# Scores of an attention in 32-row tiles of TensorE's array, from unpadded keys, two banks at a time

## The chip, the cores and the metric

One Trainium2 chip; the same program runs on all 8 cores, each on one sequence of a batch of 8, with no exchange between cores. The metric is the device time of the slowest core in microseconds. The profile is one execution, taken on the slowest core.

## The reference, cut to what matters

Each core computes four layers on x (256 rows of 128): a first cross attention with 16 heads, a mixture of 8 experts, a second cross attention, and a chain of six attention nodes. The change touches the last two. Both have 8 heads of 16 numbers:

```python
# second cross attention: y is the context, 512 rows
weight = softmax(einsum("bhqd,bhkd->bhqk", q, k) / sqrt(16))
out = einsum("bhqk,bhkd->bhqd", weight, v) @ Wo + bo

# six nodes, one after the other; nodes[-1] is the layer's input
for c in range(6):
    nsrc = min(c + 1, 5); s = c - nsrc
    q = ew[c, 0] * (nodes[c - 1] @ We[eq] + be[eq])
    k = ew[c, 1] * (nodes[s] @ We[ek] + be[ek])
    v = ew[c, 2] * (nodes[s + nsrc // 2] @ We[ev] + be[ev])
    nodes[c] = act_w[c] * mha(q, k, v) + q          # softmax over 256 keys
out = layernorm(nodes[5]) * g + b
x = x + tanh(g_ffn[1]) * out
```

Node c needs all of node c - 1 as its queries, so the nodes cannot overlap except between the two halves of their 128 rows.

## The kernel before

The kernel writes the instructions of each engine in order by hand, with semaphores between them (`wait_ge` waits until a semaphore has reached a number). Nothing reorders them: what is late on an engine holds up all that stands behind it there. Tensors live in SBUF; `ps` is PSUM with its 8 banks.

The second attention is round 0, the nodes are rounds 1 to 6. A **step** i is one half t = i % 2 (128 query rows) of round r = i // 2, so there are 14 steps. A step has **units**, one bank of 512 scores each: 8 units of one head with 512 keys in round 0, 4 units of two heads with 256 keys in the rounds after. A unit passes through `r_scores` (TensorE), `r_row_max` (VectorE, L1552), `r_exp` (ScalarE, L1198), `turn` (TensorE, four transposes, L885) and a copy into `r_probs` by VectorE (even units, L1558) or ScalarE (odd units, L1204). Then follow `r_values` in two halves (L910, products in column tiles, 32 columns wide, of the array), `inverses` (L920, the transposed inverse sums that VectorE makes in `widen`, L1579 and L1580), VectorE's `normalize` (L1592), and `output` (L930). `node_out` (ScalarE, L1216) writes the node; `queries` (L848), `q_lo_rows` (ScalarE, L1184) and `q_stack` (VectorE, L1544) prepare the next queries. A product in plain float32 counts as two passes in the trace, one in float32r as one.

A head has 16 numbers; a strip of 32 rows holds the high and the low part of its queries. `qs` holds four heads in its 128 rows. To make the scores of one head with all 128 rows of the array, the keys come from `kpad`, where the 32 rows of that head are filled and the other 96 are zero. kpad takes 128 x 8192 numbers and is cleared by one memset on GpSimd (L471). It is filled, for round 0, by ScalarE (L1171, eight copies among the experts) and GpSimd (L478, eight), for round 1 by `first_key` instructions of ScalarE (L1257) and VectorE (L1660), sixteen each of 32 rows, and for the later rounds by GpSimd's `key_pads` (L502) out of `k_hi` and `k_lo` (the keys' high and low parts).

In the rounds the scores alternate between banks 0 and 1. Unit u of a step may be made once the exponentials of the unit two places before are done. TensorE's order for step i is: turn(i-1, 2), scores(i, 0), turn(i-1, 3), scores(i, 1), values, inverses, values of step i-1, scores(i, 2), output(i-1), turn(i, 0), scores(i, 3), queries(i+1), turn(i, 1), and in each second step node_keys (L951) and node_values (L963). ScalarE's order is: copy of unit 3 of step i-1, exponentials 0 and 1, node_out(i-1), exponentials 2, q_lo_rows(i+1), copy of unit 1, exponentials 3. VectorE's is: copy of unit 2 of step i-1, maximum 0, widen(i-1), maximum 1, inverse(i-1), normalize(i-1), maxima 2 and 3, copy of unit 0, q_stack(i+1).

Ahead of the second attention, the layer norm of `xs` is applied by VectorE's two instructions of L1299 into `xn`; TensorE transposes them (L525). On GpSimd the memsets of kpad and n_v stand right behind the inverse deviation `rstd` (L409) for which those instructions wait.

## Time and profile before

| | us |
|---|---|
| median of 3 runs | 299.98 |
| range of the runs | 296.49 to 300.62 |
| span of the profiled execution | 297.4 |
| spans of the 8 cores in it | 286.2 to 297.4 |

| engine | busy us | share of the span |
|---|---|---|
| TensorE, matmuls | 255.0 | 86% |
| TensorE, weight loads (beside the matmuls) | 193.1 | 65% |
| VectorE | 206.7 | 69% |
| ScalarE | 180.2 | 61% |
| GpSimd | 94.2 | 32% |

The stages on the profiled core: first attention to about 114 us, experts to about 159, second attention to about 190, node rounds to the end. In the timelines a row is a group of like instructions: its start and length in us, engine (PE is TensorE, PEld its weight loads, DVE VectorE, ACT ScalarE, POOL GpSimd), line, what it writes and reads. The end of a matmul is modelled and includes its way through the array, so groups overlap; starts are what to compare.

### The profile page before, as it was taken

To read this page: it belongs to the slowest core of one execution; us is meant where nothing else is said; L and a number is where in the kernel's file an instruction comes from. 1 tells how busy PE (TensorE), PEld (TensorE's weight loads), DVE (VectorE), ACT (ScalarE), POOL (GpSimd) and SP (SyncE) were. 2 spreads that over 40 slices of the span, in tenths; PEclk is the share of its full clock that TensorE was granted. 3 is DMA by queue.
4 is the path that set the end of the run, shared out by engine and by line. 5 is a ranking of instruction groups with operands and counts; after the bars stand their busy time and mean duration, and the time that the engine had idled before them with its cause. 6 is when DMAs were issued, how large, how long until landed. Compare 5 with 4: busy or idle time off the path is not lost.

```text
span 297.4 us, 5894 instructions; the slowest of 8 cores (286.2 to 297.4 us)
## 1 busy us (share of the span) xinstructions
PE 255.0 (86%) x2041; PEld 193.1 (65%) x2041; DVE 206.7 (69%) x490; ACT 180.2 (61%) x507; POOL 94.2 (32%) x149
## 2 busy tenths in 40 slices
PE   2579899999999997299998798749898989898981
PEld 0133465666667565189997586539797979797860
DVE  0265268877855675989575777687878787878854
ACT  2130467666646433146894866577888888888860
POOL 1057750341000014799601000100707070707001
PEclk9999999999979999569999999957999999999996
DMA  7994000000007069400000000000000000000000
GB/s 124 229 257 105 0 0 4 0 2 0 0 2 278 8 207 445 169 1 0 2 0 3 0 2 0 3 0 2 2 0 3 1 2 2 0 3 2 0 2 19
DMA packets 2924, 14.01 MB, mean 47 GB/s; under 512 B 496, under 2 KB 752, under 8 KB 2512
## 3 DMA queue, kind: packets, MB, share of 16 engines
q1 hardware_dynamic: 2896, 13.64, 15.2%
q8 instruction: 17, 0.28, 0.4%
q14 instruction: 11, 0.09, 0.1%
HBM read 13.51 MB, written 0.13 MB: 46 GB/s over the span
## 4 chain that ended last, share of the span: by engine, by line
PE 71%; DVE 12%; ACT 5%; DMA 4%; issue 4%; POOL 2%; SPq 1%; POOLq 0%; DVEq 0%; ACTq 0%
PE ps L873 9%; PE ps L885 9%; PE ps L677 6%; PE ps L910 6%; PE ps L660 6%; PE ps L649 5%; DMA probs<-in_up 4%; PE ps L781 4%; DVE xn L1299 3%; PE ps L762 3%; DVE r_nm L1552 2%; PE ps L588 2%; DVE w L1558 2%; PE ps L951 1%; DVE parts L1565 1%
## 5 line engine op out<-in xcount | busy, mean ns | idle before, releaser
L1198 ACT ACTIVATE pq<-ps,r_nm 128x256 f32<-128x256 f32 (+1 forms) x112 | 56.0, 511 | 4.9 <-DVE r_nm L1552 3.3
L873 PE MATMUL ps<-kpad,parts 128*128 128x256 f32 (+1 forms) x224 | 47.1, 331 | 4.6 <-DVE kpad L1660 2.4
L1552 DVE TENSOR_REDUCE r_nm<-ps 128x2 f32<-128x512 f32 (+1 forms) x64 | 43.5, 684 | 9.5 <-PE ps L873 9.2
L885 PE MATMUL ps<-cst,pq 128*128 128x128 f32 x256 | 39.7, 279 | 6.2 <-DVE w L1558 5.2
L1088 ACT ACTIVATE pq<-ps,nm 128x508 f32<-128x508 f32 x32 | 22.0, 687 | 30.1 <-DVE nm L1381 30.0
L873 PEld LDWEIGHTS ps<-kpad,parts 128*128 128x128 f32 x224 | 32.3, 199 | 7.8 <-issue 7.5
L885 PEld LDWEIGHTS ps<-cst,pq 128*128 128x128 f32 x256 | 29.4, 143 | 11.7 <-issue 6.1
L502 POOL TENSOR_SCALAR kpad<-k_hi 32x256 fp32r<-32x256 f32 x40 | 16.1, 403 | 45.0 <-ACT k_hi L1225 42.2
L1204 ACT COPY w<-ps 128x512 f32<-128x512 f32 x32 | 18.9, 589 | 11.4 <-PE ps L885 10.8
L1558 DVE COPY w<-ps 128x512 f32<-128x512 f32 x32 | 21.9, 685 | 3.5 <-PE ps L885 3.5
L1198 ACT ACTIVATION_READ_ACCUMULATOR pq<-ps,r_nm 128x1 f32 x112 | 23.2, 207 | 0.0
L660 PE MATMUL ps<-cst,pq 128*128 128x128 f32 x128 | 21.2, 290 | 0.8 <-ACT pq L1088 0.8
L1381 DVE TENSOR_REDUCE nm<-ps 128x1 f32<-128x508 f32 x32 | 21.6, 675 | 0.0
L677 PE MATMUL ps<-probs,v 128*64 128x256 f32 x128 | 20.7, 410 | 0.0
L660 PEld LDWEIGHTS ps<-cst,pq 128*128 128x128 f32 x128 | 15.2, 150 | 7.4 <-issue 4.1
L465 POOL TENSOR_SCALAR a_wide<-a_inv 128x256 f32<-128x256 f32 x8 | 3.2, 404 | 52.6 <-DVE a_inv L1395 52.6
L502 POOL TENSOR_SCALAR kpad<-parts 32x256 fp32r<-32x256 f32 x40 | 15.9, 398 | 5.3 <-DVE parts L1565 2.5
L781 PE MATMUL ps<-w,pq 128*128 128x128 f32 x128 | 17.0, 280 | 0.0
L649 PE MATMUL ps<-k_st,q_hi 128*128 128x512 f32 x32 | 16.5, 514 | 0.0
L1380 DVE COPY pi<-ps 128x4 f32<-128x4 f32 x32 | 4.9, 154 | 16.6 <-PE ps L649 16.4
L1389 DVE COPY probs<-ps 128x512 f32<-128x512 f32 x16 | 11.0, 688 | 7.8 <-PE ps L660 7.6
L781 PEld LDWEIGHTS ps<-w,pq 128*128 128x128 f32 x128 | 16.1, 198 | 0.0
(229 smaller groups left out, 547.5 us busy)
## 6 DMA issues: line engine op xcount, KB each, us to landing
raw<-in_raw SPq DMA_DIRECT2D x1, 3840.0 KB, 18.8
w<-in_w1T SPq DMA_DIRECT2D x1, 2048.0 KB, 7.8
w<-in_w2T SPq DMA_DIRECT2D x1, 2048.0 KB, 8.9
probs<-in_up SPq DMA_DIRECT2D x2, 512.0 KB, 12.8
cst<-in_cst SPq DMA_DIRECT2D x1, 524.0 KB, 10.5
w_qo<-in_w_qo SPq DMA_DIRECT2D x2, 256.0 KB, 11.1
w_qo<-in_w_qo SPq DMA_DIRECT2D x1, 512.0 KB, 13.9
w_kvc<-in_w_kv SPq DMA_DIRECT2D x2, 192.0 KB, 9.6
```

The costliest lines, as they stand in the source:

```text
L502: g.tensor_scalar(kpad[rows, c % 2, part, n, :], src[rows, n // 4, :].bitcast(F32), 1.0, 0.0, ALU.mult, ALU.add).then_inc(Z[pads], 1)
L649: last = mm(ps[:, w % 2, :], q[:, h, 128 * t:128 * t + 128], k_st[:, h, :], start=(n == 0), stop=(n == 1))
L660: last = pe.transpose(ps[:, 2 + w % 2, 128 * k:128 * k + 128], pq[:, w % 4, 128 * k:128 * k + 128], ident)
L677: last = mm(ps[64 * s:64 * s + 64, bank, 0:N], v0[:, k, 64 * h:64 * h + 64], probs[:, h % 4, N * k:N * k + N], start=(k == 0), stop=(k == ...
L781: last = mm(ps[:, 4 + e % 4, c0:c0 + 128], hs[:, n % 3, h, 128 * t:128 * t + 128], w2T[:, c, :], start=(c % 4 == 0 and t == 0), stop=(c % ...
L873: last = mm(ps[:, score_bank(i, u), nk * n:nk * n + nk], qs[:, g, 128 * t:128 * t + 128], all_keys(r, part, 4 * g + j), start=(part == 0), ...
L885: last = pe.transpose(ps[:, 2 + u % 2, 128 * n:128 * n + 128], pq[:, at % 4, 128 * n:128 * n + 128], ident)
L1088: a.activation(pq[:, w % 4, 0:SM], ps[:, w % 2, 0:SM], ACT.Exp, bias=nm[:, t, h:h + 1], accum_out=a_sum[:, t, h:h + 1]).then_inc(Z["a_exp" ...
L1198: last = a.activation(pq[:, place % 4, nk * n:nk * n + nk], ps[:, score_bank(i, u), nk * n:nk * n + nk], ACT.Exp, bias=r_nm[:, t, h:h + 1] ...
L1381: v.tensor_reduce(nm[:, t, h:h + 1], ps[:, w % 2, 0:SM], AX.X, ALU.max, negate=True).then_inc(Z["a_max"], 1)
L1552: v.tensor_reduce(r_nm[:, t, 4 * g + at[0]:4 * g + at[-1] + 1], ps[:, score_bank(i, u), :].rearrange("p (n k) -> p n k", n=len(at)), AX.X, ...
L1558: v.tensor_copy(r_probs[:, i % TT, 512 * u:512 * u + 512], ps[:, 2 + u % 2, :]).then_inc(Z["copied_even"], 1)
```

## The change

The scores are made in tiles of 32 rows of the array (`tile_position=(32 * j, 0)`): a matmul reads 32 rows of queries and the 32 rows of its head's keys, straight from `c_k` (round 0) or `k_hi` and `k_lo` (later rounds, now with two buffers each). kpad is gone, with its memset, its copies and `key_pads`; the first keys are made by four instructions of 128 rows on each of ScalarE and VectorE. In the rounds a unit now holds heads u and u + 4, and two units are made in one block whose matmuls alternate between two tiles of rows and two banks. The order around these blocks on TensorE is new; the orders of ScalarE and VectorE in the rounds are not. In round 0 a unit is made alone, as before.

```diff
 def of_unit(r, u):
-    per = H1 // UNITS[r]
-    return u * per // 4, [u * per % 4 + j for j in range(per)]
+    return [u] if r == 0 else [u, u + H1 // 2]
...
             pool.wait_ge(Z["pv_pair"], PAIRS)
-            g.memset(kpad[:, :, :, :, :].bitcast(F32), 0.0)
             g.memset(n_v[:, :, :, :, :], 0.0).then_inc(Z["zeroed"], 1)
...
-            for c in range(1, NODES):
-                key_pads(c)
...
-            def r_scores(i, u):
+            def r_scores(i, us):
...
+                for u in us:
+                    pe.wait_ge(Z["qs_done"], 2 * i + of_unit(r, u)[-1] // 4 + 1)
-                free = before(i) + u - (3 if r == 0 else 2) + 1
+                free = before(i) + us[-1] - (3 if r == 0 else 2) + 1
                 if free > 0:
                     pe.wait_ge(Z["r_exp_done"], free)
...
+                for n in range(len(of_unit(r, us[0]))):
                     for part in range(2):
-                        last = mm(ps[:, score_bank(i, u), nk * n:nk * n + nk], qs[:, g, 128 * t:128 * t + 128],
-                                  all_keys(r, part, 4 * g + j), start=(part == 0), stop=(part == 1))
+                        for u in us:
+                            g, j = divmod(of_unit(r, u)[n], 4)
+                            rows = slice(32 * j, 32 * j + 32)
+                            keys_of = c_k[rows, part, g, :] if r == 0 else (k_hi, k_lo)[part][rows, (r - 1) % 2, g, :]
+                            last[u] = mm(ps[:, score_bank(i, u), nk * n:nk * n + nk], qs[rows, g, 128 * t:128 * t + 128], keys_of,
+                                         start=(part == 0), stop=(part == 1), tile_position=(32 * j, 0))
...
                 if i > TT:
                     turn(i - 1, 2)
-                r_scores(i, 0)
+                    turn(i - 1, 3)
+                r_scores(i, [0, 1])
                 if i > TT:
-                    turn(i - 1, 3)
-                r_scores(i, 1)
-                if i > TT:
+                    own_rows(i - 1)
+                    inverses(i - 1)
                     r_values(i - 1, 0)
-                    inverses(i - 1)
                     r_values(i - 1, 1)
-                r_scores(i, 2)
-                if i > TT:
                     output(i - 1)
                 turn(i, 0)
-                r_scores(i, 3)
+                r_scores(i, [2, 3])
...
-                if n >= CHUNKS // 2 - H1:
...
-                    a.copy(kpad[rows, 0, :, h, :], c_k[rows, 0, h // 4, :].bitcast(F32).rearrange("p (h s) -> p h s", h=2)).then_inc(Z["kc_pads_a"], 1)
...
-            for m in range(12):
-                first_key_lo(m)
+            for t in range(TT):
+                first_key_lo(t)
```

TensorE before, one step of the rounds (L885 is a turn, L873 one unit of scores, L900 and L930 the node's own rows and the output product, L910 values, L920 the inverse sums):

```order
L885 MATMUL ps<-cst,pq 128x128 x4
L873 MATMUL ps<-kpad,parts 128x256 x4
L885 MATMUL ps<-cst,pq 128x128 x4
L873 MATMUL ps<-kpad,parts 128x256 x4
L900 MATMUL ps<-outT,f_o 128x128
L910 MATMUL ps<-w,n_v 32x128 x8
L920 MATMUL ps<-cst,r_wide 128x128
L910 MATMUL ps<-w,n_v 32x128 x8
L873 MATMUL ps<-kpad,parts 128x256 x4
L930 MATMUL ps<-r_ctx,f_o 128x128
L885 MATMUL ps<-cst,pq 128x128 x4
L873 MATMUL ps<-kpad,parts 128x256 x4
```

TensorE at the same place now (L858 is the turn, L845 the scores with the high and the low part of the keys, two units in four rows, L869 and L908 own rows and output, L888 values, L898 the inverse sums):

```order
L858 MATMUL ps<-cst,pq 128x128 x8
L845 MATMUL ps<-k_hi,parts 128x256 x2
L845 MATMUL ps<-k_lo,parts 128x256 x2
L845 MATMUL ps<-k_hi,parts 128x256 x2
L845 MATMUL ps<-k_lo,parts 128x256 x2
L869 MATMUL ps<-outT,f_o 128x128
L898 MATMUL ps<-cst,r_wide 128x128
L888 MATMUL ps<-w,n_v 32x128 x16
L908 MATMUL ps<-r_ctx,f_o 128x128
L858 MATMUL ps<-cst,pq 128x128 x4
L845 MATMUL ps<-k_hi,parts 128x256 x2
L845 MATMUL ps<-k_lo,parts 128x256 x2
```

Both turns stand ahead of both units of scores, the inverse sums ahead of all values, and unit 2's scores moved from ahead of the output product to behind the next turn.

GpSimd before, behind the first attention (L409 makes rstd, L478 fills kpad for round 0, L484 and L485 scale weights):

```order
L409 TENSOR_TENSOR rstd<-var_e,cst 128x2
L471 MEMSET kpad 128x8192
L472 MEMSET n_v 128x1024
L478 TENSOR_SCALAR kpad<-c_k 32x2x256 x8
L484 TENSOR_SCALAR f_o<-raw,cst 128x128
L485 TENSOR_SCALAR f_o<-raw,cst 128x128
```

GpSimd at the same place now (L406 makes rstd):

```order
L406 TENSOR_TENSOR rstd<-var_e,cst 128x2
L467 MEMSET n_v 128x1024
L471 TENSOR_SCALAR f_o<-raw,cst 128x128
L472 TENSOR_SCALAR f_o<-raw,cst 128x128
L471 TENSOR_SCALAR f_o<-raw,cst 128x128
```

One memset and the fill of kpad are gone; the rest moved up.

## Rows read from the trace of the kernel before

**Rows 1.** The page, its chain that ended last: shares of the span by engine

```profile
PE 71%; DVE 12%; ACT 5%; DMA 4%; issue 4%; POOL 2%; SPq 1%; POOLq 0%; DVEq 0%; ACTq 0%
```

**Rows 2.** Stretches: us, busy of PE, PEld, DVE, ACT, POOL, then clock, DMA, GB/s

```profile
160.00:190.30 30.30, 26.02 (x295) 19.95 (x293) 21.48 (x55) 20.21 (x54) 1.73 (x3) 1.00 0.00 1
190.30:202.00 11.70, 6.03 (x28) 5.12 (x29) 8.71 (x26) 8.33 (x25) 0.56 (x1) 0.65 0.00 1
...
242.86:257.67 14.81, 13.98 (x155) 12.20 (x155) 12.05 (x29) 12.56 (x46) 6.46 (x17) 1.00 0.01 1
```

**Rows 3.** Timeline of ScalarE in the rounds: start us, length us, line, operation

```profile
206.51 0.22 ACT L1198 ACTIVATION_READ_ACCUMULATOR pq<-ps,r_nm 128x1 f32 x1
...
243.66 0.23 ACT L1198 ACTIVATION_READ_ACCUMULATOR pq<-ps,r_nm 128x1 f32 x1
...
248.13 0.47 ACT L1198 ACTIVATE pq<-ps,r_nm 128x256 f32<-128x256 f32 x1
...
251.01 0.24 ACT L1198 ACTIVATION_READ_ACCUMULATOR pq<-ps,r_nm 128x1 f32 x1
...
287.55 0.23 ACT L1198 ACTIVATION_READ_ACCUMULATOR pq<-ps,r_nm 128x1 f32 x1
```

**Rows 4.** Timeline of TensorE in one step of the rounds

```profile
243.94 0.66 PE L885 MATMUL ps<-cst,pq 128*128 128x128 f32 x4
244.35 0.71 PE L873 MATMUL ps<-kpad,parts 128*128 128x256 f32 x4
...
245.79 0.33 PE L920 MATMUL ps<-cst,r_wide 128*128 128x128 f32 x1
246.05 0.65 PE L910 MATMUL ps<-w,n_v 128*32 128x128 f32 x16
246.62 0.74 PE L873 MATMUL ps<-kpad,parts 128*128 128x256 f32 x4
247.20 0.40 PE L930 MATMUL ps<-r_ctx,f_o 128*128 128x128 f32 x2
247.44 0.60 PE L885 MATMUL ps<-cst,pq 128*128 128x128 f32 x4
```

**Rows 5.** Timeline of TensorE in the second attention, a turn and a values block

```profile
185.34 0.60 PE L885 MATMUL ps<-cst,pq 128*128 128x128 f32 x4
185.87 1.08 PE L910 MATMUL ps<-w,c_v 128*32 128x128 f32 x32
```

**Rows 6.** Timeline of VectorE in two steps of the rounds

```profile
244.13 0.68 DVE L1552 TENSOR_REDUCE r_nm<-ps 128x2 f32<-128x512 f32 x1
244.73 0.19 DVE L1579 RECIPROCAL r_inv<-r_sum 128x8 f32<-128x8 f32 x1
...
246.76 0.29 DVE L1592 TENSOR_TENSOR r_ctx<-ps,rsum 128x128 f32<-128x128 f32 x1 [0.31 <-PE ps L910]
247.40 0.69 DVE L1552 TENSOR_REDUCE r_nm<-ps 128x2 f32<-128x512 f32 x1 [0.35 <-PE ps L873]
...
252.39 0.19 DVE L1579 RECIPROCAL r_inv<-r_sum 128x8 f32<-128x8 f32 x1
252.61 0.23 DVE L1580 COPY r_wide<-r_inv 128x128 f32<-128x128 f32 x1
```

**Rows 7.** Timeline of TensorE's weight loads: scores behind the column-tiled values

```profile
246.62 0.53 PEld L873 LDWEIGHTS ps<-kpad,parts 128*128 128x128 f32 x4 [0.20 <-issue]
```

**Rows 8.** Timelines of GpSimd and VectorE behind the first attention

```profile
116.37 6.92 POOL L471 MEMSET kpad<- 128x8192 f32 x1
123.24 0.95 POOL L472 MEMSET n_v<- 128x1024 f32 x1
...
116.46 7.87 DVE L1299 TENSOR_SCALAR xn<-xs,mv,rstd 128x128 f32<-128x128 f32 x2 [0.84 <-POOL rstd L409]
```

**Rows 9.** Timeline of TensorE among the experts and in the first step of round 1

```profile
153.68 0.98 PE L762 MATMUL ps<-x_parts,parts 128*128 128x256 f32 x6 [0.46 <-DVE pq L1476]
...
200.95 1.19 PE L873 MATMUL ps<-kpad,parts 128*128 128x256 f32 x4 [2.42 <-DVE kpad L1660]
```

More of the change, by code:

```diff
@@ L1671, in _ @@
                     widen(i - 1)
-                else:
-                    for m in range(12, len(FIRST_KEYS)):
-                        first_key_lo(m)
                 r_row_max(i, 1)
```

141 lines of the change are left out of this document (56 added, 85 removed).

## The prediction, made before the changed kernel had run

> **What bounds the kernel now.** I read the chain of waits first. TensorE holds 71% of it, VectorE 12% and ScalarE 5% [rows 1], so a change to TensorE's work has to be read inside the stages that this change touches. The busy times by stretch give those stages [rows 2]. In the second attention (160.0 to 190.3 us) TensorE is busy 26.02 us of 30.30, VectorE 21.48, ScalarE 20.21. At the entry to the node rounds (190.3 to 202.0) nobody is full and TensorE's granted clock averages 0.65. In one steady round, two steps long (242.86 to 257.67), TensorE is busy 13.98 of 14.81 us at a clock of 1.00, ScalarE 12.56, VectorE 12.05. So ScalarE would stop a round at 12.56 even if TensorE became free.
>
> That TensorE is nearly full says only that its line of work is well packed today. The packing rests on order, and the change rewrites the order, so I then read one step instruction by instruction on three engines.
>
> In the text A is the moment at which ScalarE has finished the exponentials of a step's last unit. For the step that ends there A = 243.66 + 0.23 = 243.89 us, for the next one 251.01 + 0.24 = 251.25: one step is 7.36 us. From step 2 (A = 206.51 + 0.22 = 206.73) to step 13 (287.55 + 0.23 = 287.78) there are 11 steps in 81.05 us, 7.37 each [rows 3]. Five numbers of a step matter: unit 0's scores of step i are made before A (their bank is free once unit 2 has been exponentiated). The turn of unit 3 starts at A + 0.05 and unit 1's scores at A + 0.46; the transposed inverse sums start at A + 1.90; the scores of unit 2 at A + 2.73; and the output product at A + 3.31 [rows 4]. The exponentials of unit 2 start at A + 4.24 and the step closes 3.12 us later [rows 3].
>
> **The change in the node rounds.** Now both score units 0 and 1 are one block that wants both banks, so it stands behind the exponentials of unit 3 (A) and the turn of unit 3. The scores of units 2 and 3 are one block behind the output product and turn(i, 0). Nothing on ScalarE or VectorE is reordered. I walk one step with the durations of the steady round; offsets are from A.
>
> - turn 3 starts at 0.05. The next group in another array mode starts 0.53 after a turn starts (185.34 to 185.87, [rows 5]), against 0.41 to a group in the same mode (243.94 to 244.35, [rows 4]): the scores start at 0.58.
> - From a score group's start to VectorE's maximum is 246.62 to 247.40, 0.78 [rows 4, 6]: the maximum of unit 0 starts at 1.36. I give the paired block the time of one unit, two tiles running side by side.
> - VectorE's next instruction starts 0.60 after a maximum (244.13 to 244.73), and reciprocal plus widening copy take 0.45 (252.39 to 252.61 + 0.23) [rows 6]. The sums are ready at 2.41. Here is the first new wait: TensorE has long done own_rows and now idles for the sums, with the whole values block queued behind; before, the first half of the values stood ahead of them.
> - 0.05 to the transposition of the sums, 0.26 to the values (245.79 to 246.05, [rows 4]): 2.72. The values are now 16 products in one block, 32 passes, which take 1.08 [rows 5], and 0.06 until VectorE multiplies (246.05 + 0.65 to 246.76, [rows 4, 6]): 3.86.
> - 0.29 + 0.05 for the multiplication: the output product starts at 4.20, against 3.31 now. 0.24 to turn(i, 0) (247.20 to 247.44, [rows 4]), 0.53 to the score block of units 2 and 3: 4.97, against 2.73 now. Its wait for unit 1's exponentials costs nothing: that unit's maximum starts at 2.41, they start 0.73 later and take twice 0.47 or so, about 4.1.
> - 0.78 to the maximum (5.75), 0.73 to the exponentials of unit 2 (247.40 to 248.13, [rows 3, 6]): 6.48. Behind them ScalarE still has q_lo_rows, the copy and unit 3: 3.12 as now [rows 3]. The step closes at 9.60.
>
> So a step takes **9.60 us in place of 7.37**: 11 steps, 11 x 2.23 = +24.5 us. TensorE does less work in it, and waits more: the shorter work is off the path, and the later start of two score blocks is on it. The additional work of every second step (node_keys and node_values on TensorE, key_lo on VectorE) falls into the wait before the next turn of unit 2 and adds nothing. Step 13 drops q_lo_rows before and after alike. After the last A the same instructions end the kernel; I count 0.
>
> The price of the paired block is not in the trace. Bounds: nothing beyond one unit's time (taken, since the 32 passes of the column-tiled values take 1.08 us together, so that different tiles of this array do overlap [rows 5]), or a full second group, 246.62 to 247.20, 0.58 [rows 4], twice a step: +12.8 us over 11 steps.
>
> The change of array mode: the walk holds 0.12 for it (0.53 against 0.41). Bounds: 0, and 0.20, the time for which the weight loader stands still when the scores follow the column-tiled values [rows 7]. The Trainium skill (TensorEngine Tiling (Array Packing), "Key Properties") says that a change of the tiling mode, other than a change of tile, drains TensorE; and that different tiles can load weights and multiply in parallel. By the first the change pays at every border of a score block, by the second the pair is worth its name. The trace agrees with the first in those 0.20 us.
>
> **The change in the second attention.** Here a unit is one head, so two matmuls use the same tile and nothing runs side by side; each of the 16 units now stands between two changes of mode. TensorE is the fullest engine in this stretch, so 32 x 0.12 = +3.8 us (0 to 32 x 0.20 = 6.4).
>
> **What is removed.**
> - The memset of kpad runs on GpSimd from 116.37 for 6.92 us and n_v's behind it for 0.95; VectorE's two xn instructions start at 116.46 and take 7.87, ending as the memsets do [rows 8]. TensorE waits for them. With kpad's memset gone VectorE waits for n_v's alone: **-6.9 us**, all of it on the path. The Trainium skill (SBUF — State Buffer, "Terms") says that VectorE and GpSimd contend for one pair of ports that is held for a whole instruction and that the loser is blocked fully. The trace agrees: 7.87 us for two instructions.
> - ScalarE's eight kpad copies among the experts leave one visible wait of TensorE, 0.46 us [rows 9]: -0.5. GpSimd's copies of c_k lie beside other work: 0; the cover is the expert stage itself.
> - The first keys: 16 instructions on each of ScalarE and VectorE become 4 and 4. TensorE waited 2.42 us for the last of them [rows 9]. But its block now also waits for all keys at once and then for unit 1's exponentials. Between 0 and 2.4 I take -0.7, since most of the wait is refilled by these.
> - The per-round key_pads on GpSimd: hidden now, 0; the cover is a whole round.
>
> **Sum**, against the profiled execution's 297.4: 297.4 + 24.5 + 3.8 - 6.9 - 0.5 - 0.7 = 317.6. The median of the runs, 299.98, is 2.6 above that span, so the forecast is **320 us**.
>
> **Rivals.**
> - *Faster, chance 0.07.* TensorE is the bound and the order costs nothing. Each step saves up to 2 x 0.58, ScalarE stops it at 12.56 / 2 = 6.28, so 11 x 1.09 = 12.0, less the 4.3 net of the rest: 297.4 - 12.0 - 4.3 + 2.6 = 284 us. For it: TensorE's 13.98 of 14.81. Against: the walk, in which each link is a wait written in the code. It decides from a step of 7.37 + 4.3 / 11 = 7.76 us downwards.
> - *Within 2%, chance 0.06.* Steps between about 7.2 and 8.3 us, the rest's gain eating the loss: some 300 us. It needs a link of the walk of over 1.3 us to be hidden; I find none.
> - *The pair runs one after the other, chance 0.10.* The loads of both tiles have 128 columns each as now, and if they share one path the block is twice as long: 320 + 12.8 = 333 us.
> - *The clock falls in the rounds, chance 0.20.* TensorE would idle at least 2.6 us of 9.60 in a step (9.60 less 13.98 / 2). At the entry to the rounds, where it is busy 6.03 of 11.70, the clock averages 0.65 of 2.4 GHz, so 1.2 GHz for most of it [rows 2]. TensorE's links in the walk sum to 4.26 us; half as much again is 2.1 a step, 23 us over all, 343; over half the steps 332. Against it: from the values block to turn(i, 1) TensorE's work has but one short wait in each step.
>
> **How the numbers follow.** The forecast has 0.57, with its own range 309 to 327: no cost of mode changes takes 6.4 off (3.8 + 11 x 0.24), the whole wait at the first keys 1.7, and 0.2 a step either way 2 more; 0.20 in place of 0.12 everywhere adds 4, longer memset cover 2. The overall range goes up to 342, which takes in the serial pair and all but the worst of the clock; the cases below 309 (0.13) and part of the last stay out. Over 2% (about what a measurement of this kernel can tell from no change) slower: 0.57 + 0.10 + 0.20 = 0.87; within 0.06; faster 0.07.
>
> **What would show it.** Right: A to A about 9.6 us in the rounds; a wait of TensorE for r_wide of about 1 us and one for unit 3's exponentials of over 1 us in each step; ScalarE waiting for the maximum of unit 2 after node_out; xn at 116 us ending by 117.5; in the second attention 0.2 us more for each unit. Wrong: a step under 8 us, or scores of units 2 and 3 starting less than 4 us after A; a score pair whose two maxima come 0.5 us apart (serial tiles); a granted clock under 0.9 in the rounds.

## The result and the profile after

The changed kernel takes 351.68 us (median of 4 runs, 350.82 to 352.16) against 298.86 us for the kernel before on the same chip (4 runs, 296.49 to 300.62): 1.180 times as long, with a 95% interval of 1.171 to 1.189. I had forecast 320 us, range 309 to 342. The direction was forecast, the size was not: the kernel lost 52.8 us where I had worked out 20. Some executions, whatever the kernel, are slower with a lower clock on the cores of one die (one of 305.2 us, with 0.87 to 0.92 on one die and 0.97 on the other, beside three of 289.2 to 289.8 for the last kernel of this document), so a median is given with its range where its runs lie far apart.

The chain that ended last looks almost as before [rows 1]. What has changed is the row of the granted clock, here in 40 slices of the span in tenths of full speed.

```profile
PEclk9999999999998989965555859569675596855856
...
PE 73%; DVE 11%; ACT 8%; DMA 3%; issue 3%; POOL 1%; SPq 1%; POOLq 0%; DVEq 0%
```

The next fence answers to [rows 2]: stretches of the changed kernel's slowest core, with length, busy time of PE, PEld, DVE, ACT and POOL, clock, DMA share and GB/s. They are the way from the first xn to the first scores of the second attention, from there to the first scores of the rounds, and from there to the end.

```profile
108.24:149.31 41.07, 38.05 (x312) 35.69 (x312) 28.24 (x82) 22.43 (x57) 9.11 (x14) 0.91 0.18 54
149.31:200.10 50.79, 45.71 (x261) 29.10 (x262) 23.85 (x58) 19.77 (x52) 1.46 (x3) 0.59 0.00 1
200.10:349.70 149.60, 116.85 (x920) 89.86 (x920) 72.81 (x177) 74.85 (x258) 1.09 (x2) 0.68 0.01 2
```

The same three stretches of the kernel before:

```profile
116.46:165.22 48.76, 38.41 (x313) 35.78 (x312) 37.15 (x82) 27.46 (x65) 28.21 (x23) 0.86 0.12 50
165.22:196.48 31.26, 25.65 (x262) 19.82 (x262) 23.45 (x61) 20.64 (x56) 1.46 (x3) 0.96 0.00 1
196.48:297.40 100.92, 86.37 (x920) 74.73 (x920) 78.32 (x187) 76.96 (x267) 33.12 (x82) 0.94 0.01 3
```

The reader is to see three things. The first stretch is 7.7 us shorter. The second is 19.5 us longer, with 261 matmuls that keep TensorE busy 45.71 us instead of 25.65, at a clock of 0.59. The rounds are 48.7 us longer, at 0.68. Against that the profiled core reached its first xn 8.2 us earlier (the cores of one execution differ by about as much there), which leaves the 52.3 us by which the spans differ.

In the middle of the second attention TensorE has, by the trace, no idle time at all and yet half its clock, the lower of its two levels, 1.2 GHz. Ten microseconds, and the instructions in them:

```profile
170.00:180.00 10.00, 10.00 (x32) 6.26 (x31) 4.28 (x11) 4.09 (x10) 0.00 (x0) 0.50 0.00 0
```

```profile
172.46 1.22 PE L845 MATMUL ps<-c_k,parts 32*128 32x512 f32 x2
173.61 1.11 PE L858 MATMUL ps<-cst,pq 128*128 128x128 f32 x4
174.65 1.22 PE L845 MATMUL ps<-c_k,parts 32*128 32x512 f32 x2
```

One unit there takes 2.19 us (172.46 to 174.65).

In the rounds the clock changes between its two levels. From its first group of scores on, one step fell into a stretch of full clock and shows the walk of the prediction; TensorE, to be read against [rows 4]:

```profile
210.70 0.38 PE L845 MATMUL ps<-k_hi,parts 32*128 32x256 f32 x2
...
211.37 0.49 PE L869 MATMUL ps<-outT,f_o 128*128 128x128 f32 x2
212.59 0.33 PE L898 MATMUL ps<-cst,r_wide 128*128 128x128 f32 x1 [0.73 <-DVE r_wide L1542]
...
214.34 0.49 PE L908 MATMUL ps<-r_ctx,f_o 128*128 128x128 f32 x2 [0.41 <-DVE r_ctx L1554]
214.67 0.60 PE L858 MATMUL ps<-cst,pq 128*128 128x128 f32 x4
215.20 0.38 PE L845 MATMUL ps<-k_hi,parts 32*128 32x256 f32 x2
...
218.79 0.63 PE L858 MATMUL ps<-cst,pq 128*128 128x128 f32 x4 [1.78 <-DVE w L1521]
```

The new waits stand where they were expected: 0.73 us for the inverse sums, 1.78 us ahead of the turn of unit 2; for unit 3's exponentials it is 0.45 us after that turn (219.87), and 1.11 on core 3 (234.48). From the pair's first scores to the step's last exponential (219.82) it is 9.12 us; the walk has 9.02.

How long a whole step takes shows in ScalarE's last instruction of each step. On the profiled core the first, second, third and last of the twelve ends are

```profile
209.10 0.24 ACT L1165 ACTIVATION_READ_ACCUMULATOR pq<-ps,r_nm 128x1 f32 x1
...
219.58 0.24 ACT L1165 ACTIVATION_READ_ACCUMULATOR pq<-ps,r_nm 128x1 f32 x1
...
232.47 0.24 ACT L1165 ACTIVATION_READ_ACCUMULATOR pq<-ps,r_nm 128x1 f32 x1
...
338.27 0.22 ACT L1165 ACTIVATION_READ_ACCUMULATOR pq<-ps,r_nm 128x1 f32 x1
```

and two ends that follow each other on core 3 of the same execution, where TensorE's mean clock was 0.94:

```profile
234.19 0.23 ACT L1165 ACTIVATION_READ_ACCUMULATOR pq<-ps,r_nm 128x1 f32 x1
...
243.94 0.24 ACT L1165 ACTIVATION_READ_ACCUMULATOR pq<-ps,r_nm 128x1 f32 x1
```

A step takes 9.75 us on core 3, near the forecast 9.60. The step from 219.58 to 232.47, at a clock of 0.50 throughout, takes 12.89, and the mean of the profiled core's eleven steps is 11.74.

xn, to be read against [rows 8]:

```profile
108.24 1.01 DVE L1262 TENSOR_SCALAR xn<-xs,mv,rstd 128x128 f32<-128x128 f32 x2 [0.84 <-POOL rstd L406]
```

### The profile page after: what moved, and what is told of

It reads as the page before. It is cut to its first block, busy times and chain, and to the rows that moved or that the text cites. A ratio compares the mean times of both kernels' runs of the same rounds, so it can differ in the third digit from the quotient of the medians.

```text
span 349.7 us, 5692 instructions; the slowest of 8 cores (336.5 to 349.7 us)
## 1 busy us (share of the span) xinstructions
PE 297.8 (85%) x2041; PEld 214.0 (61%) x2041; DVE 192.2 (55%) x478; ACT 171.6 (49%) x487; POOL 43.1 (12%) x60
## 4 chain that ended last, share of the span: by engine, by line
PE 73%; DVE 11%; ACT 8%; DMA 3%; issue 3%; POOL 1%; SPq 1%; POOLq 0%; DVEq 0%
PE ps L858 12%; PE ps L845 11%; PE ps L888 8%; PE ps L648 5%; PE ps L631 5%; DVE r_nm L1515 5%; PE ps L752 4%; ACT pq L1165 4%; PE ps L620 4%; PE ps L733 3%; DMA cst<-in_cst 3%; PE ps L908 2%; ACT parts L1153 2%; PE ps L898 2%; PE ps L929 1%
## 5 line engine op out<-in xcount | busy, mean ns | idle before, releaser
L858 PE MATMUL ps<-cst,pq 128*128 128x128 f32 x256 | 57.0, 368 | 16.6 <-DVE w L1521 8.6
L858 PEld LDWEIGHTS ps<-cst,pq 128*128 128x128 f32 x256 | 41.9, 192 | 29.0 <-ACT pq L1165 15.8
L1171 ACT COPY w<-ps 128x512 f32<-128x512 f32 x32 | 18.8, 588 | 32.3 <-PE ps L858 32.3
L479 POOL TENSOR_TENSOR rstd<-var_e,cst 128x1 f32<-128x1 f32 x4 | 2.2, 557 | 183.0 <-DVE var_e L1560 183.0
L1344 DVE TENSOR_REDUCE nm<-ps 128x1 f32<-128x508 f32 x32 | 21.6, 677 | 0.0
L631 PE MATMUL ps<-cst,pq 128*128 128x128 f32 x128 | 20.1, 280 | 1.3 <-ACT pq L1064 1.3
L888 PE MATMUL ps<-w,n_v 128*32 128x128 f32 x384 | 20.7, 384 | 0.0
L845 PE MATMUL ps<-k_hi,parts 32*128 32x256 f32 x96 | 19.4, 410 | 1.5 <-DVE k_lo L1621 1.5
L631 PEld LDWEIGHTS ps<-cst,pq 128*128 128x128 f32 x128 | 14.6, 145 | 7.3 <-issue 3.8
L845 PE MATMUL ps<-c_k,parts 32*128 32x512 f32 x32 | 16.8, 655 | 0.9 <-issue 0.9
L888 PEld LDWEIGHTS ps<-w,n_v 128*32 128x32 f32 x384 | 14.9, 153 | 3.4 <-issue 2.1
L845 PEld LDWEIGHTS ps<-k_hi,parts 32*128 32x128 f32 x96 | 12.0, 244 | 7.4 <-issue 7.4
L845 PE MATMUL ps<-k_lo,parts 32*128 32x256 f32 x96 | 16.2, 343 | 0.0
L1439 DVE SCALAR_TENSOR_TENSOR pq<-w_kvc,ps 128x512 f32<-128x512 f32 x16 | 11.0, 687 | 8.4 <-ACT w_kvc L1136 7.4
```

The costliest lines, as they stand in the source:

```text
L631: last = pe.transpose(ps[:, 2 + w % 2, 128 * k:128 * k + 128], pq[:, w % 4, 128 * k:128 * k + 128], ident)
L845: last[u] = mm(ps[:, score_bank(i, u), nk * n:nk * n + nk], qs[rows, g, 128 * t:128 * t + 128], keys_of, start=(part == 0), stop=(part == ...
L858: last = pe.transpose(ps[:, 2 + u % 2, 128 * n:128 * n + 128], pq[:, at % 4, 128 * n:128 * n + 128], ident)
L888: last = mm(ps[32 * j:32 * j + 32, 6 + t, 256:384], vals[:, k, 2 * j + half, :], r_probs[:, t, p0:p0 + 128], start=(r == 0 and half == 0 a ...
L1171: a.copy(r_probs[:, i % TT, 512 * u:512 * u + 512], ps[:, 2 + u % 2, :]).then_inc(Z["copied_odd"], 1)
L1344: v.tensor_reduce(nm[:, t, h:h + 1], ps[:, w % 2, 0:SM], AX.X, ALU.max, negate=True).then_inc(Z["a_max"], 1)
```

## The experiments

The theory after the first look was that the 32-row tiles lower the clock, since the second attention has the same order of work as before and no idle time. The rival was that the new order and its waits do it.

### Two by two: order against tiles

Over the changed kernel, one run takes all 128 rows for the scores of the second attention, one for all scores, one keeps 32-row tiles and puts the order of the rounds back (one unit at a time), and one does both.

```diff
-                            rows = slice(32 * j, 32 * j + 32)
+                            size = 128      # 128 if r == 0 else 32, in the first run
+                            at = 32 * j // size * size
+                            rows = slice(at, at + size)
...
+                            where = {} if size == 128 else dict(tile_position=(at, 0))
```

```diff
+                r_scores(i, [0])
+                if i > TT:
                     turn(i - 1, 3)
-                r_scores(i, [0, 1])
+                r_scores(i, [1])
...
+                    r_values(i - 1, 0)
                     inverses(i - 1)
-                    r_values(i - 1, 0)
                     r_values(i - 1, 1)
+                r_scores(i, [2])
+                if i > TT:
                     output(i - 1)
                 turn(i, 0)
-                r_scores(i, [2, 3])
+                r_scores(i, [3])
```

> The changed kernel, but the scores of the second attention (the steps before the node rounds) are multiplied over all 128 rows of the key and query strips instead of one head's 32 rows; they then add up four heads, so this part of the output is another function, with the same number of matmuls and columns. The rounds keep their 32-row tiles and their new order. Theory A (the 32-row tiles lower the granted clock, though TensorE has no idle time): TensorE's 10 us windows in the second attention go from 0.50 back to above 0.9, that stage takes 31 to 34 us instead of 50.8, the rounds stay at about 150 us, and the kernel runs in about 333 us (329 to 340). Theory B (the clock falls there for another reason, such as what stands ahead of the stage or the time that this stretch begins): the clock stays at 0.50, the stage at 50 us, the kernel at 350 us.

> The changed kernel with all scores, those of the rounds too, multiplied over all 128 rows (sums of four heads, so the output is another function); the order of the instructions is that of the change, two banks at a time. Theory A (rows lower the clock): the granted clock in the rounds is above 0.9, a step takes 9.6 to 10.5 us instead of 12 on the mean, the rounds 125 to 135 us, the kernel 308 to 320 us; what is left over the kernel before is then the price of the new order. Theory B (the new order's waits lower the clock): the rounds still change between 1.0 and 0.5, a step takes about 12 us, and the kernel 330 to 350 us.

> The changed kernel, but in the rounds TensorE's instructions stand in the order of before, one score unit at a time (turn 2, scores 0, turn 3, scores 1, values, inverses, values, scores 2, output, turn 0, scores 3); all scores stay in 32-row tiles, and the result is the reference's. Theory A (rows lower the clock): the second attention stays at 0.50 and 50 us, the rounds change between 1.0 and 0.5 as they do now, a step takes 9 to 11 us, and the kernel 325 to 345 us. Theory B (the new order's waits lower the clock of the rounds): the rounds run at above 0.9 with steps of about 7.4 us, 100 us in all, and the kernel takes about 303 us.

> Both edits together: the old order in the rounds and all scores over 128 rows (sums of four heads, so the output is another function). What is left of the change is that no padded keys are written and that the 7.9 us normalization no longer stands beside the large memset. Theory A and theory B both expect the kernel before less about 8 us: second attention 31 us, steps of about 7.4 us, clock at 0.95, in all 288 to 296 us. If it stays above 305 us, a third cause (the missing copies of GpSimd and ScalarE, other waits) is at work.

| scores | new order | old order |
|---|---|---|
| 32-row tiles | 351.7 | 320.4 |
| second attention 128 rows, rounds 32 | 333.2 (330.1 to 336.4) | |
| 128 rows | 321.1 | 288.7 |

The kernel before took 296.74 us beside them. Down the columns the tiles cost 30.6 and 31.7 us, along the rows the order costs 31.3 and 32.4. The last two stretches (second attention, rounds) of the four runs, in the order of the list above:

```profile
153.70:185.20 31.50, 26.64 (x261) 20.46 (x262) 22.80 (x58) 19.54 (x52) 1.46 (x3) 0.94 0.01 1
185.20:329.30 144.10, 110.87 (x920) 85.88 (x920) 72.73 (x177) 74.98 (x258) 1.09 (x2) 0.73 0.01 2
```

```profile
154.50:185.20 30.70, 25.17 (x261) 19.34 (x262) 22.47 (x58) 19.28 (x52) 1.47 (x3) 1.00 0.01 1
185.20:318.80 133.60, 91.46 (x920) 78.10 (x920) 71.87 (x177) 74.99 (x258) 1.10 (x2) 0.92 0.01 2
```

```profile
154.20:202.00 47.80, 42.65 (x261) 27.07 (x261) 23.65 (x58) 19.77 (x52) 1.46 (x3) 0.61 0.00 1
202.00:315.90 113.90, 101.99 (x920) 78.55 (x920) 75.94 (x177) 74.08 (x258) 1.09 (x2) 0.93 0.01 3
```

```profile
154.10:184.80 30.70, 25.20 (x261) 19.37 (x261) 22.52 (x58) 19.33 (x52) 1.47 (x3) 1.00 0.01 1
184.80:286.10 101.30, 87.52 (x920) 75.74 (x920) 73.47 (x177) 73.50 (x258) 1.10 (x2) 0.94 0.01 3
```

In the second attention the tiles are the whole story, under either order of the rounds: with 128 rows the clock is 0.94 to 1.00 and the stage 31 us on every core of these runs, with 32 rows 0.57 to 0.67 and 45 to 51 us. In the rounds neither theory had it. The new order alone leaves the clock at 0.92, though TensorE is busy only 91.46 of 133.60 us. The 32-row tiles alone leave it at 0.93. Only both together bring it to 0.68 (0.73 in the first run). The rounds' 48.3 us over the last run are 32.3 for the order over 128 rows, 12.6 for the tiles in the old order, and 3.4 that appear only with both. These 3.4 us are not the price of the clock: a pair of tiles side by side is quicker than two units over 128 rows one after the other, so the order costs less with the tiles, and the clock takes back more than that. With both, a step is 9.75 us near the full clock and 11.74 on the mean; over eleven steps that makes the clock's price in the rounds some 22 us (an estimate from these two).

What the tiles cost in the old order at full clock shows in the starts of TensorE's instructions, first in the old order with 32-row tiles, then with 128 rows. From a turn to its scores it is 0.58 against 0.41 us, from the last of them to what follows 0.20 against 0.12.

```profile
231.06 0.66 PE L858 MATMUL ps<-cst,pq 128*128 128x128 f32 x4
231.64 0.38 PE L845 MATMUL ps<-k_hi,parts 32*128 32x256 f32 x1
...
232.11 0.27 PE L845 MATMUL ps<-k_lo,parts 32*128 32x256 f32 x1
232.31 0.49 PE L869 MATMUL ps<-outT,f_o 128*128 128x128 f32 x2
```

```profile
231.93 0.66 PE L861 MATMUL ps<-cst,pq 128*128 128x128 f32 x4
232.34 0.36 PE L848 MATMUL ps<-k_hi,parts 128*128 128x256 f32 x1
...
232.77 0.28 PE L848 MATMUL ps<-k_lo,parts 128*128 128x256 f32 x1
232.89 0.38 PE L872 MATMUL ps<-outT,f_o 128*128 128x128 f32 x2
```

Each way in and out of the small tiles costs 0.20 to 0.25 us; with 48 units in the rounds that is 10 to 12 of the 12.6 us (an estimate).

### One part alone in the kernel before

```diff
-                        last = mm(ps[:, score_bank(i, u), nk * n:nk * n + nk], qs[:, g, 128 * t:128 * t + 128],
-                                  all_keys(r, part, 4 * g + j), start=(part == 0), stop=(part == 1))
+                        rows = slice(32 * j, 32 * j + 32) if r == 0 else slice(0, 128)
+                        keys_of = c_k[rows, part, g, :] if r == 0 else all_keys(r, part, 4 * g + j)
+                        where = dict(tile_position=(32 * j, 0)) if r == 0 else {}
+                        last = mm(ps[:, score_bank(i, u), nk * n:nk * n + nk], qs[rows, g, 128 * t:128 * t + 128],
+                                  keys_of, start=(part == 0), stop=(part == 1), **where)
```

> The kernel before, with one part of the change alone: the scores of the second attention read the unpadded strips in 32-row tiles; memset, copies, the rounds and the order of everything stay, and the result is the reference's. Theory A (these tiles lower the clock): TensorE at 0.50 in the second attention, that stage 48 to 51 us instead of 31.3, the kernel 297 + 18 = 315 us (312 to 320). Theory B (it was something else of the change, the missing padding work for one): stage 31 to 35 us, kernel 297 to 301 us.

Measured: 314.50 us beside 298.13, 1.062 (1.052 to 1.073). The stage took 45.2 us, at 0.67; over the eight cores 45.1 to 50.9 us, at 0.59 to 0.67, where the kernel before has 30.8 to 31.3 us at 0.96 to 0.99. This one edit alone makes the kernel 16 us slower, with nothing else of the change in it.

### The two parts of the order

Both start from the run with all scores over 128 rows in the new order (321.1 us), so that the clock is nearly out of the way (0.92 in the rounds). One puts the scores of unit 2 back ahead of the output and those of unit 3 behind turn 0; the other puts scores 0 back between the turns and the first values ahead of the inverses, and leaves the pair 2, 3.

> The run with all scores over 128 rows in the new order (321.1 us, steps of 10.09 us at a clock of 1.00), with one part of the order put back: scores of unit 2 stand alone ahead of the output, those of unit 3 behind turn 0, instead of the pair behind both. Sums of four heads, so the output is another function. Theory C (the step is a chain, and it is the late pair 2 and 3 that lengthens it): a step falls by 1.5 to 2.5 us to 7.6 to 8.6, the kernel to 293 to 305 us. Rival D (the first half of the order, both turns and both inverses ahead of the values, lengthens it): a step falls by under 0.8 us, the kernel stays at 312 to 321 us.

> The run with all scores over 128 rows in the new order (321.1 us, steps of 10.09 us), with the other part of the order put back: scores 0 between turns 2 and 3, the first values ahead of the inverses; the pair of units 2 and 3 stays behind turn 0. Sums of four heads, so the output is another function. The run that put unit 2 back alone has steps of 8.59 us, the old order 7.57 us. If the two parts add up, a step here takes 10.09 - 1.02 = 9.1 us and the kernel 307 to 312 us. If the pair of 2 and 3 sets the step alone, as long as it is there, it stays at 9.8 to 10.1 us and 318 to 321 us. If each part is enough to free the chain, 8.6 us and 300 us.

Measured: 299.47 us with unit 2 early, 307.29 us with the first half back. Between the same exponentials of two steps the three runs read as follows: new order, unit 2 early, first half back.

```profile
227.35 0.50 ACT L1168 ACTIVATE pq<-ps,r_nm 128x256 f32<-128x256 f32 x1
...
237.44 0.50 ACT L1168 ACTIVATE pq<-ps,r_nm 128x256 f32<-128x256 f32 x1
```

```profile
230.00 0.50 ACT L1170 ACTIVATE pq<-ps,r_nm 128x256 f32<-128x256 f32 x1
...
238.60 0.50 ACT L1170 ACTIVATE pq<-ps,r_nm 128x256 f32<-128x256 f32 x1
```

```profile
239.43 0.50 ACT L1170 ACTIVATE pq<-ps,r_nm 128x256 f32<-128x256 f32 x1
...
248.43 0.50 ACT L1170 ACTIVATE pq<-ps,r_nm 128x256 f32<-128x256 f32 x1
```

The steps are 10.09, 8.60 and 9.00 us, and about 7.55 with the old order. The late pair costs 1.5 us a step, the late start of the first half 1.1, and the two add up in the step (2.6 against 2.5 for the whole order); over the whole kernel the parts are 21.6 and 13.8 us, 35.4 against 32.4. The steps of the first (8.60, forecast 7.6 to 8.6) and the second (9.00, forecast 9.1) bear out theory C and the adding of parts. Over 128 rows the order's cost is the chain, not the clock: all but one of the eleven steps of the 321.1 us run on its slowest core have the full clock.

The same edit with 32-row tiles in the rounds (second attention over 128 rows):

> The run with the second attention over 128 rows and unit 2 ahead of the output (299.5 us, steps of 8.59 us), with the rounds' scores in 32-row tiles as in the change; only the second attention adds up four heads, so its output is another function. With the change's order the same pair of runs took 333.2 and 321.1 us, in the old order 18 us were the second attention's and 13 us the rounds'. Theory E (in the rounds the clock falls where the tile changes meet idle time of TensorE, and stays up where TensorE is busy): its clock changes between 1.0 and 0.5 as in the change, the kernel takes 315 to 325 us. Rival F (the clock stays at 1.00, and 32-row tiles cost their changes alone, 3 pairs of changes of 0.2 us a step, 11 steps): 304 to 310 us.

Measured: 312.39 us, between the two forecasts. Its rounds have a mean clock of 0.87 (0.85 to 0.91 over the cores), with steps of 8.9 us at full clock, 0.3 more than over 128 rows, and others of 10 to 12. With the change's order they had 0.70 to 0.74. Shortening TensorE's waits made the clock fall less often, not never.

### What about the small tiles lowers the clock

> The changed kernel, with the scores of the second attention in 64-row tiles (two heads added up, so this part of the output is another function); the rounds keep 32-row tiles and the new order. The tile changes between scores and turns stay as often as now, but each score matmul uses twice the rows. The run with 128 rows took 333.2 us, with 31.5 us for this stage and a clock of 1.00 in its middle; the changed kernel 351.7 us, 50.8 us, 0.50. Theory A1 (the granted clock follows how many rows work): it lies between the two or at the upper level, stage 33 to 42 us, kernel 335 to 343 us. Theory A2 (any change of the tile's size lowers the clock, however many rows): the stage stays at about 50 us and 0.50, the kernel at 350 us. In both the price of the tile changes themselves (0.2 us for a way in and out, 16 units: 3 us) stays.

Measured: 352.39 us, the second attention 47.7 us at 0.64 on the slowest core, as with 32 rows; that spoke for A2, the changes of tile. But the cores part. Six of them take 44.3 to 50.7 us at 0.60 to 0.70; the other two keep the full clock through the stage, which no core of the profiled executions with 32 rows so far did. Core 3:

```profile
154.50:188.50 34.00, 28.33 (x263) 18.78 (x263) 22.81 (x58) 19.73 (x52) 1.46 (x3) 1.00 0.00 1
```

So the changes of tile, as many as before, do not bring the clock down on every core, and they cost some 3.3 us in the stage where they don't (34.0 against 30.7). The next two test A2: a short matmul in a 32-row tile ahead of each unit, in the old order with all scores over 128 rows, and half as many changes with the same matmuls.

```diff
+                            if r == 0 and part == 0:
+                                mm(ps[:, score_bank(i, u), 0:64], qs[0:32, g, 128 * t:128 * t + 128], c_k[0:32, part, g, 0:64],
+                                   start=True, stop=True, tile_position=(0, 0))
```

> The run in the old order with all scores over 128 rows (288.7 us, clock 1.00 in the second attention, that stage 30.7 us), with one added matmul of 64 columns in a 32-row tile ahead of the 128-row scores of each of the second attention's 16 units; they overwrite what it wrote. Sums of four heads, so the output is another function. Theory A2 (changing the tile's rows back and forth lowers the clock): TensorE's clock falls to 0.50 in this stage, it takes about 45 to 50 us, the kernel 303 to 308 us. Rival A3 (it is the long matmuls in partial tiles, those of 512 columns, that lower it, not the changes): the clock stays at 1.00, the stage takes 31 to 35 us (16 times 0.2 us and less), the kernel 289 to 293 us.

Measured: 292.64 us against 288.66. From 160 to 170 us of the slowest core the changes happen in every unit, and the clock stands at 1.00:

```profile
160.00:170.00 10.00, 10.00 (x86) 7.50 (x87) 6.22 (x12) 5.84 (x15) 0.32 (x1) 1.00 0.01 2
```

So changes of tile as such do not hold the clock down. That core did have 0.66 in the ten microseconds before, and its stage took 38.2 us; the other seven have 0.99 to 1.00 and 35.3 to 35.4 us, just over what A3 allowed.

```diff
-                turn(i, u)
-                if s + LEAD < len(units):
-                    r_scores(*units[s + LEAD])
+                if s % 2 == 0:
+                    turn(i, u)
+                    turn(*units[s + 1])
+                    for m in (s + LEAD, s + LEAD + 1):
+                        if m < len(units):
+                            r_scores(*units[m])
```

> The kernel before with the scores of the second attention in 32-row tiles (314.5 us, 0.50 and an hour glass of two thirds partial tiles in this stage), now two turns and then the scores of two units at a time, so that the tile's rows change half as often with the same matmuls; the result is the reference's. Theory A2 (changes lower the clock): the clock of the stage rises over 0.6, the stage falls from 45 to 50 us to under 42 us, the kernel to 305 to 310 us. Rival A3 (the time spent in partial tiles lowers it, however often it changes): 0.50 as now, the kernel 312 to 318 us.

Measured: 306.67 us, inside A2's 305 to 310, against 314.50 without the edit. The slowest core does not show why: its clock is 0.65 (0.67 without the edit), its stage 42.1 us instead of 45.2. Others do: four of the eight have 0.76 to 0.81 and 36.2 to 38.5 us, where without the edit no core has more than 0.67 or less than 45.1. So with half the changes, and the work in longer groups of a kind, the low level ends earlier on half of the cores. Changes of tile are not enough to bring the clock down, but beside long matmuls in small tiles they, or the order that goes with them, have a part in it.

That left the matmuls themselves as the first suspect: long ones over some of the rows. The last four runs put work over all 128 rows beside them, or take half of them away. In the first two the kernel before, with its second attention in 32-row tiles, gets one or two more matmuls per unit:

```diff
+                if r == 0:
+                    for part in range(2):   # range(1) in the run with one
+                        mm(ps[:, score_bank(i, u), :], qs[:, g, 128 * t:128 * t + 128], c_k[:, part, g, :], start=True, stop=True)
```

> The kernel before with the second attention in 32-row tiles (314.5 us, clock 0.50 there, stage 45.2 us), with two added matmuls of 512 columns over all 128 rows ahead of each unit's scores, which then overwrite them; the result is the reference's. Theory A4 (the clock follows how much of the time goes to matmuls over all rows; long matmuls in partial tiles count for little): the clock of the stage comes back to 0.9 or more, the units' 16 x 2 x 0.22 us of added work are more than given back, the stage takes 38 to 42 us, the kernel 307 to 312 us, less than without the added work. Rival A5 (partial tiles lower the clock, whatever stands beside them): 0.50, the stage 57 to 60 us, the kernel 325 to 330 us.

> As the run with two added matmuls over all rows per unit of the second attention, with one. Theory A4: a clock between 0.5 and 1.0 or back at 0.9, the kernel 304 to 316 us. Rival A5: 0.50, the stage 51 to 53 us, the kernel 319 to 323 us.

Measured: 323.48 us with two (1.087, 1.079 to 1.095; six runs of 317.1 to 355.7) and 322.24 with one. The first is in neither range, and the cores of its profiled execution say why: they part, on both dies. Stretch 160 to 190 us of cores 0 and 4 with two added matmuls a unit, and of core 0 with none:

```profile
160.00:190.00 30.00, 29.00 (x117) 17.06 (x117) 10.76 (x21) 10.87 (x29) 0.32 (x1) 0.60 0.00 1
```

```profile
160.00:190.00 30.00, 29.52 (x235) 18.57 (x234) 17.36 (x39) 15.39 (x38) 0.90 (x2) 1.00 0.00 1
```

```profile
160.00:190.00 30.00, 29.90 (x154) 18.03 (x154) 14.08 (x29) 12.26 (x30) 0.32 (x1) 0.56 0.00 1
```

Core 4 keeps the full clock nearly through the stage, and four others with it: 0.97 to 0.98, and 40.9 to 41.5 us for a stage that takes 45.1 us at the least without the added work. The other three have 0.74 to 0.76 and 51.4 to 51.8 us. Core 0 loses the clock within the stage, at 164.6 us, and has it back at 188.5, still in the same work.

With one added matmul all eight cores have 0.56 to 0.63 in the stage, the slowest 0.56 over 59.4 us, and the kernel pays for the work: rival A5's range, though its stage is longer than A5's 51 to 53 us.

> The kernel before with every other unit of the second attention in 32-row tiles and the others over all rows from the padded keys; the result is the reference's. Theory A4 and theory A3 (the share of time in partial tiles decides): a clock of 0.8 or more, the stage 33 to 37 us, the kernel 299 to 304 us. Rival (a few long partial tiles are enough to lower it): 0.50, the stage 45 us, the kernel 312 to 316 us.

```diff
+                        strip = r == 0 and u % 2 == 0
+                        rows = slice(32 * j, 32 * j + 32) if strip else slice(0, 128)
...
+                        where = dict(tile_position=(32 * j, 0)) if strip else {}
```

Measured: 300.76 us, 1.008 (1.002 to 1.014). From the first scores of the second attention to the first of the rounds it is 33.1 us on the slowest core, as theories A3 and A4 had it, at nearly the full clock; but core 1 of the same execution loses it:

```profile
161.30:194.40 33.10, 28.02 (x262) 20.09 (x262) 23.74 (x61) 20.96 (x56) 1.46 (x3) 0.95 0.00 1
```

```profile
154.30:193.10 38.80, 34.07 (x261) 23.82 (x261) 24.26 (x61) 21.30 (x56) 1.46 (x3) 0.77 0.00 1
```

Five cores have 0.94 to 0.95 and 32.9 to 33.1 us, three 0.77 to 0.78 and 38.8 to 38.9. Eight units of sixteen in small tiles lower the clock less, and on fewer cores, but it is not untouched; the kernel shows little of it since the three are not its slowest cores.

> The changed kernel with the second attention over all rows (333.2 us, rounds of 144 us with a clock that changes between 1.0 and 0.5), with one added matmul of 256 columns over all 128 rows per unit ahead of the rounds' scores, which overwrite it; the rounds keep their 32-row tiles and their order, and only the second attention's sums of four heads make its output another function. Theory A4 (in the rounds too): the clock of the rounds rises to 0.9 or more, a step takes 10.7 to 11 us at most, the kernel 322 to 330 us. Rival (the clock of the rounds falls for the idle time of TensorE in the chain, which this work, put on the chain, does not fill): 336 to 342 us.

Measured: 338.41 us, the rival's range. But here too the cores part. Stretch 190 to 290 us of core 3, which ends at 335.6 us, and of core 6, which ends at 311.8:

```profile
190.00:290.00 100.00, 84.41 (x666) 68.30 (x663) 49.06 (x115) 53.05 (x183) 0.00 (x0) 0.70 0.00 1
```

```profile
190.00:290.00 100.00, 72.48 (x790) 57.61 (x789) 56.11 (x135) 61.27 (x212) 0.00 (x0) 0.98 0.00 1
```

Without the added work no core kept its clock (0.858 to 0.877 over the span, 319.3 to 329.3 us); with it two of eight did (0.955 and 0.954), and one or two in each of the other three runs (0.939 to 0.960). The other six have 0.857 to 0.869, as without the work. So A4's direction shows in the rounds on a quarter of the cores, its size does not.

### A faster version

The only gain of the change was the memset out of xn's way. That can be had alone: in the kernel before, the memset in eight pieces, half behind the last scores of the first attention and half behind its last values, all ahead of the statistics' power.

```diff
+            pool.wait_ge(Z["a_score"], UNITS0)
+            for n in range(4):
+                g.memset(kpad[:, 0, n // 2, 4 * (n % 2):4 * (n % 2) + 4, :].bitcast(F32), 0.0)
+            pool.wait_ge(Z["pv_pair"], PAIRS)
+            for n in range(4):
+                g.memset(kpad[:, 1, n // 2, 4 * (n % 2):4 * (n % 2) + 4, :].bitcast(F32), 0.0)
+            g.memset(n_v[:, :, :, :, :], 0.0).then_inc(Z["zeroed"], 1)
             rstd_of(ln_var[1], ln_rstd[1])

-            pool.wait_ge(Z["pv_pair"], PAIRS)
-            g.memset(kpad[:, :, :, :, :].bitcast(F32), 0.0)
-            g.memset(n_v[:, :, :, :, :], 0.0).then_inc(Z["zeroed"], 1)
```

> The kernel before with the memset of the padded keys cut into eight pieces and moved ahead of the statistics' power, half of it behind the last scores of the first attention and half behind its last values, instead of standing beside the normalization; the result is the reference's. If the 7.9 us of that normalization were the memset's doing and on the path, it takes about 1.0 us, and the kernel 6 to 9 us less than before, 288 to 291 us. If the pieces now stand in VectorE's way ahead of it, or the time is needed elsewhere anyway, 294 to 298 us.

Measured: 289.73 us beside 298.13, 0.977 (0.964 to 0.989): faster, by 1 to 4%. It computes the reference's result and is the fastest kernel of this study that does. GpSimd (the second half of the pieces) and VectorE in it:

```profile
109.94 3.65 POOL L473 MEMSET kpad<- 128x1024 f32 x4
```

```profile
115.36 0.60 DVE L1303 TENSOR_SCALAR xn<-xs,mv,rstd 128x128 f32<-128x128 f32 x2 [0.85 <-POOL rstd L409]
```

## Why the prediction was wrong

- **The second attention.** The step "32 x 0.12 = +3.8 us (0 to 32 x 0.20 = 6.4)" failed. The stage grew by 19.5 us. I costed the change of mode and left the duration of everything else in the stage as it was, at a clock of 1.00; the clock fell to 0.59. The price of a change of mode itself was right: 0.17 in and 0.08 out, 0.25 a unit, is the 0.24 that I took, and the stage grew by 3.3 us on the cores that took 64-row tiles at the full clock. The Trainium skill (TensorEngine Tiling (Array Packing), "Key Properties") says that a change of the tiling mode drains TensorE. The traces agree, with that 0.25 us.
- **The clock in the rounds.** The forecast's second step that failed is that a step keeps the durations of the steady round, which were read at a clock of 1.00. In the changed kernel the rounds ran at 0.68. The walk gives 9.60 us a step; near the full clock it is 9.75, at the lower level 12.89, on the mean 11.74. Of the 41 us that the second attention and the rounds took over their terms (15.7 and 24.9), some 38 are the clock, by estimate: 16 in the second attention (19.5 less 3.3) and 22 in the rounds.
- **The clock rival.** It had 0.20, stood only in the rounds and hung on TensorE's idle time: "TensorE would idle at least 2.6 us of 9.60 in a step". Idle time alone hardly brought the clock down (0.92 in the new order over 128 rows, with TensorE idle for 32% of the rounds), small tiles alone did so no more (0.93 in the old order), and both together did; in the second attention it fell with no idle time in the trace. The Trainium skill (TensorE: Matmul & The Clock Gate, "HAM oscillation — how this bites in real kernels") puts the oscillation of a kernel's clock down to long waits between its groups of matmuls. The second attention does not agree: 10.00 of 10.00 us busy at 0.50. The rival's 343 us were the nearest of my numbers to the 351.7, for a cause that the runs only half bear out. It also took 2.1 us for a step at the lower level, half of TensorE's links again; such a step took 3.1 more than one near the full clock, and the mean came out near only because not every step was low.
- **The walk through a step.** At full clock its links held: 3.64 us from the pair's scores to the output product (3.62 in the walk), 0.53 from the turn to the next scores, and both new waits are there; only output to turn took 0.33 instead of 0.24. "A step takes 9.60 us in place of 7.37" holds for the full clock, 9.75 on core 3; on the profiled core even the step shown took 10.48, since the turns at its start ran at the lower level. The 32 us that the order costs over 128 rows are not this term: there the pair runs one unit after the other, 1.03 us instead of 0.67 twice a step, and a step takes 10.09.
- **The pair side by side.** Right: eight matmuls of a pair take 0.67 us from the first start to the next group (210.70 to 211.37), against 1.03 over 128 rows in the new order (228.40 to 229.43 in the 321.1 us run). The serial rival was wrong.
- **xn and the memset.** Right: -6.9 forecast, xn 1.01 instead of 7.87 us, and with the 0.5 for the experts -7.4 against -7.7 for the whole stretch. The new version shows that it is on the path: it gains 8.4 us (3 to 11 by its interval) by that alone.
- **The range.** It ended at 342 because I left out "all but the worst of the clock". The worst was what happened.

What stays open is the rule by which the clock is granted. The runs show that long matmuls over 32 rows in every unit go with the lower level on every profiled core, though they are but 16.8 of TensorE's 45.7 busy us in the changed kernel's second attention; over 64 rows, or in every other unit, on some of the cores; and that work over all rows beside them, or half as many changes of tile, holds or brings back the upper level on some. They show no limit at which it turns, and why cores with the same program part was not found. Nor did any run change what stands between the scores, the four transposes of each turn, or the length of the small matmuls by itself, so it is not shown that the rows alone decide.

## What to carry to other kernels

Padding that looks like waste may be what keeps TensorE at its full clock: before replacing products over all rows by small tiles, try one stage alone and read its granted clock, on every core. A block that needs two banks at once waits for the later of both; in a chain of short stages that cost 1.5 us a step here, more than the 0.7 that the pairs gave back by running side by side. And a long memset on GpSimd belongs where VectorE has nothing to do, not merely off the critical engine.

## What had not been expected of the hardware

- TensorE at 0.50 of its clock for 30 us while busy 29.9 of them (in the changed kernel, 160 to 190 us).
- The same stage with more work could be shorter: 40.9 to 41.5 us on five cores with 32 added matmuls over all rows, 45.1 us or more on every core without them (one profiled execution each).
- Cores with the same program parted: with 64-row tiles two had 1.00 in the second attention and six 0.60 to 0.70.
- Low clock and idle time are not the same thing: rounds over 128 rows with TensorE 68% busy kept 0.92.
